# One mask product per score bank for two heads, and the own scores of segment 0 moved into their usual step

## The edit

In every unit the first pair of heads no longer has a mask product of its own: its score products announce it, and after the score products of the second pair one product per bank adds the mask to both heads of that bank, 256 columns in two stretches. The second pair's score products no longer start a new accumulation group. In VectorE's program the own scores and the window maxima of segment 0 go from ahead of the loop into step 2 of it, and the moments of rows of segments 2 and 3 go ahead of the block mean. Nothing else of the program changes: the halves of keys and values are made where they were.

```diff
--- before.py
+++ after.py
@@ -1280,11 +1280,16 @@
                         n = (g + 1) * P
                         for h in range(2 * pair, 2 * pair + 2):
                             rows = slice(h * DH, (h + 1) * DH)
-                            nc.tensor.matmul(score(u, h), qT[rows, a, t * P:(t + 1) * P], k_mean[rows, seg // G % 2, a, 0:n],
-                                             start=True, stop=False)
-                        for h in range(2 * pair, 2 * pair + 2):
-                            last = nc.tensor.matmul(score(u, h)[:, g * P:n], identb[:], maskb[:, 0:P], start=False, stop=True)
-                        last.then_inc(first_pair if pair == 0 else s_ready, 1)
+                            last = nc.tensor.matmul(score(u, h), qT[rows, a, t * P:(t + 1) * P], k_mean[rows, seg // G % 2, a, 0:n],
+                                                    start=pair == 0, stop=False)
+                        if pair == 0:
+                            last.then_inc(first_pair, 1)
+                        else:
+                            for b in range(2):
+                                masked = ps[:, b, :].rearrange("p (k x) -> p k x", k=PAIRS)[:, :, g * P:n]
+                                last = nc.tensor.matmul(masked, identb[:], maskb[:, 0:PAIRS * P].rearrange("p (k x) -> p k x", k=PAIRS),
+                                                        start=False, stop=True)
+                            last.then_inc(s_ready, 1)
 
                     def score_pairs(u):
                         for pair in range(PAIRS):
@@ -1910,12 +1915,10 @@
                         nc.vector.tensor_tensor(share[:, some], pick0[:, some], pick1[:, some], ALU.add).then_inc(share_ready, 1)
                         dve.wait_ge(share_ready, m + 1)
 
+                    for k in range(G, GROUPS):
+                        moments(dve, xa, slots_of(k), slots_of(k), R * NORMS.index(("head", k)))
                     block_mean(0)
                     largest(0)
-                    own_scores(0, range(3))
-                    window_max(0, 0)
-                    for k in range(G, GROUPS):
-                        moments(dve, xa, slots_of(k), slots_of(k), R * NORMS.index(("head", k)))
 
                     for s in range(UNITS + 4):
                         now = s < UNITS
@@ -1942,7 +1945,7 @@
                         if now:
                             if q in (2, 3):
                                 low_part(dve, nc.vector, seg, q - 2, low_ready)
-                            if q == 2 and seg:
+                            if q == 2:
                                 own_scores(seg, range(3))
                                 window_max(seg, 0)
                             if q == 4:
```

## The program it belongs to

```python
def nsa(x, Wq, Wk, Wv, Wg, Wo):
    ...
    kc = kb.mean(3)                       # mean key of each block of 4 tokens
    vc = vb.mean(3)
    sc = jnp.einsum('bhsd,bhnd->bhsn', q, kc) * scale
    blk_end = jnp.arange(nb) * C + (C - 1)
    cmask = blk_end[None, :] <= t[:, None]
    pc = msoftmax(sc, cmask[None, None])
    oc = jnp.einsum('bhsn,bhnd->bhsd', pc, vc)
    own = t // C
    not_own = jnp.arange(nb)[None, :] != own[:, None]
    sel_scores = jnp.where(not_own[None, None], pc, -1.0)
    top_idx = jax.lax.top_k(sel_scores, NSEL - 1)[1]
    ...                                   # exact attention over the own and the best block
    sf = jnp.einsum('bhsd,bhskd->bhsk', q, sk) * scale
    pf = msoftmax(sf, fmask)
    of = jnp.einsum('bhsk,bhskd->bhsd', pf, sv)
    ...                                   # and over a window of the token and the one before it
    sw = jnp.einsum('bhsd,bhsjd->bhsj', q, kw) * scale
    pw = msoftmax(sw, (wpos >= 0)[None, None])
    ow = jnp.einsum('bhsj,bhsjd->bhsd', pw, vw)
    g = jax.nn.sigmoid(x @ Wg).reshape(b, s, 3, H).transpose(0, 3, 1, 2)
    o = g[..., 0:1] * oc + g[..., 1:2] * of + g[..., 2:3] * ow
    return o.transpose(0, 2, 1, 3).reshape(b, s, H * DH) @ Wo
```

## The kernel as it stood

| what | value |
|---|---|
| median of 3 runs | 1216.5 us (1216.21 to 1217.02) |
| profiled execution, slowest core's own time | 1213.64 us |
| span of the profiled core (core 2) | 1211.8 us |
| spans of the 8 cores | 1203.8 to 1211.8 us |
| busy: PE, DVE, ACT, POOL | 86%, 76%, 63%, 54% |
| chain that ended last: PE, DVE, ACT, issue | 42%, 29%, 11%, 5% |
| mask products (L1286): records, weight load, product in the records | 512, median 98 ns, median 229 ns |
| score products (L1283): records | 1024 |
| own scores and window maxima of segment 0 ahead of the loop, VectorE, seven instructions | 0.42 + 0.69 + 0.42 + 0.42 + 0.22 + 0.17 + 0.16 = 2.50 us |
| granted TensorE clock by slice of 30 us, first eight slices | 9 8 7 7 6 9 9 9 tenths |

### One profiled run, no edit

How to read it: one execution, slowest core, us unless ns; L and a number is a source line. 1 busy time by engine, 2 the same in 40 slices (tenths; PEclk the granted TensorE clock), 3 DMA queues, 4 the chain that set the end, 5 groups by cost and what they waited for, 6 DMA issues and landing times.

```text
span 1211.8 us, 22954 instructions; the slowest of 8 cores (1203.8 to 1211.8 us)
## 1 busy us (share of the span) xinstructions
PE 1045.8 (86%) x7652; PEld 739.8 (61%) x7652; DVE 916.8 (76%) x1801; ACT 761.1 (63%) x2365; POOL 651.9 (54%) x1072
## 2 busy tenths in 40 slices
PE   2866589989998999889988998899899988996798
PEld 1634456656676667666765666667566766664566
DVE  2462288888888888878887887888888777788586
ACT  2331477776777677667766767677777665763233
POOL 1211155666657575766758575665757567465210
PEclk9877699998998999899998999899999897997899
DMA  4000000000000000000000000000000000002000
GB/s 120 18 1 18 9 1 10 2 9 2 9 1 10 6 23 2 9 2 9 2 9 2 28 2 9 2 9 1 10 7 4 1 10 1 10 1 71 1 19 18
DMA packets 8034, 14.53 MB, mean 12 GB/s; under 512 B 1208, under 2 KB 3968, under 8 KB 7792
## 3 DMA queue, kind: packets, MB, share of 16 engines
q1 hardware_dynamic: 7920, 13.08, 3.4%
HBM read 6.80 MB, written 2.10 MB: 7 GB/s over the span
## 4 chain that ended last, share of the span: by engine, by line
PE 42%; DVE 29%; ACT 11%; issue 5%; POOL 2%; DMA 1%; DVEq 0%; ACTq 0%; POOLq 0%
PE ps L1317 7%; PE ps L1283 5%; DVE neg_max L1724 5%; DVE o_tok L1796 5%; ACT e_tok L1103 5%; DVE hot L1733 4%; PE ps L1346 4%; PE ps L1248 3%; DVE lg L1747 3%; DVE prod L1741 3%; PE ps L1286 2%; PE ps L1220 2%; PE ps L1361 2%; PE ps L1439 2%; PE ps L1243 2%
## 5 line engine op out<-in xcount | busy, mean ns | idle before, releaser
L1103 ACT ACTIVATE e_tok<-ps,neg_max 128x128 f32<-128x128 f32 (+1 forms) x384 | 157.1, 423 | 136.8 <-DVE neg_max L1724 135.9
L1317 PE MATMUL ps<-kv_part,hot 128*128 128x256 f32 x1280 | 212.2, 309 | 5.3 <-DVE prod L1741 5.3
L1317 PEld LDWEIGHTS ps<-kv_part,hot 128*128 128x128 f32 x1280 | 175.8, 194 | 25.9 <-issue 17.9
L1733 DVE TENSOR_SCALAR hot<-ps,e_top 128x512 bf16<-128x512 f32 x192 | 137.2, 737 | 40.2 <-ACT e_blk L1040 34.5
L1283 PE MATMUL ps<-k_mean,big_a 32*128 32x256 f32 (+1 forms) x1024 | 157.8, 385 | 6.0 <-ACT e_tok L1103 5.4
L971 POOL TENSOR_TENSOR terms<-v_sel,pt 128x512 f32<-128x512 f32 x126 | 143.2, 1201 | 4.9
L1741 DVE TENSOR_TENSOR prod<-ps,qs 128x512 f32<-128x512 f32 x128 | 87.8, 686 | 76.2 <-ACT v_sel L1160 75.8
L1796 DVE TENSOR_REDUCE o_tok<-terms 128x256 f32<-128x1792 f32 (+1 forms) x64 | 141.5, 2211 | 0.5 <-POOL terms L1502 0.4
L1040 ACT ACTIVATE e_blk<-ps 128x512 f32<-128x512 f32 x192 | 116.3, 631 | 28.9 <-PE ps L1346 27.1
L1346 PE MATMUL ps<-const,e_tok 128*128 128x128 f32 x768 | 121.0, 281 | 1.8 <-ACT pv_t L1040 1.2
L1283 PEld LDWEIGHTS ps<-k_mean,big_a 32*128 32x128 f32 x1024 | 79.9, 190 | 57.5 <-issue 44.8
(11 more groups left out here) (239 smaller groups left out, 2330.0 us busy)
## 6 DMA issues: line engine op xcount, KB each, us to landing
kv_prev<-kv SPq DMA_DIRECT2D x16, 254.0 KB
w<-nsa_w SPq DMA_DIRECT2D x1, 1050.0 KB
w<-nsa_w SPq DMA_DIRECT2D x2, 525.0 KB, 3.7
kv<-x SPq DMA_DIRECT2D x2, 512.0 KB, 6.9
x_store<-v_sel SPq DMA_DIRECT2D x2, 512.0 KB, 2.7
own_prod<-moe_w SPq DMA_DIRECT2D x2, 512.0 KB, 4.9
qs<-x_store SPq DMA_DIRECT2D x2, 512.0 KB, 4.7
out<-kv SPq DMA_DIRECT2D x4, 256.0 KB, 2.1
```

The source lines that it names most:

```text
L1103: nc.scalar.activation(e_tok[:, s % 2, h, 0:n], score(s, h), ACT.Exp, bias=max_of(s)[:, h:h + 1], accum_out=sums[:, t, 0, a * HC + h:a * H ...
L1317: last = nc.tensor.matmul(dst, one, kv_part[:, c, part, a * HC + h, :], start=(c == 0 and part == 0), stop=(c == g and part == PARTS - 1))
L1733: nc.vector.tensor_scalar(hot0[:, c, :], x_bank(("e", u, c)), e_top[:, 0:1], None, ALU.is_ge).then_inc(hot0_ready, 1)
```

## Measured

Change in run time: -0.72%.

The kernel after takes 1208.17 us (median of 4 runs, 1207.48 to 1209.96), the kernel before 1216.76 us (4 runs). The ratio is 0.9928 with a 95% interval of 0.9908 to 0.9948, a gain of 8.6 us. Executions in which the cores of one die lose several per cent of their clock are left out of every ratio here, and a ratio is not the plain quotient of the medians printed beside it. The forecast was 1198.5 us with a range from 1191 us, so the direction held and the size did not: 18 us were forecast, and the time lies 1.2 us above the range.

A forecast was written before the change was run, and what follows sets the result against it. At the loop's start VectorE waits for the previous keys' transfer and other engines for its mark; in the loop TensorE leads, in places by little. 1216.5 - 11 (start) - 7 (mask products) = 1198.5 us, range 1191 to 1207 us.

The forecast's parts named there:

- The failed step is the mask products: In each loop unit, two 256-column products replace four, cutting TensorE work by 0.15 to 0.22 us; 7 us counted.
- The start, forecast at 11 us: At the loop's start: 10.0 us for the earlier mark plus 2.5 us of clock minus 1.5 us for own scores.
- the earlier mark: At the loop's start, VectorE marks the first best block at about 130.6 us instead of 140.56 us, 10.0 us earlier.
- 1.5 us for the own scores: In step 2, own scores of 2.5 us meet 1.10 us of VectorE idle time, costing about 1.5 us.
- The clock that the pause was thought to cost: At the loop's start, the first gather after the pause takes 3.54 us; full clock there gives back 2 to 3 us.
- The share of the chain: In the loop, mask products hold 2% of the chain, 24 of 1212 us; halving gives at most 12 us, 7 counted.
- The strongest way to a slower time: In the loop, 256 strided two-head mask products each stall TensorE 0.2 us or more, ending near 1225 us.

## Review

### Why the forecast was right in its direction and wrong in its size

**The main cause of the gain is the start of the loop.** Before, VectorE waited for a transfer of 13 us ahead of the loop, and the other engines waited for its first mark of a best block. With that wait moved into the loop, and the mask products left as they were, the kernel took 0.9898 of the time before (0.9862 to 0.9934). With the mask products changed and the wait left, it took 1.0008 (0.9985 to 1.0031). The whole change measures 0.9928 (0.9908 to 0.9948), 8.6 us.

**The failed step is the mask products, forecast at 7 us.** The forecast counted 0.44 us for four products in a unit, took 0.22 to 0.3 us for two of twice the width, and concluded that a unit's work on TensorE falls by 0.15 to 0.22 us. The merged pair takes 0.33 us, and the transposes that now follow the first pair's scores rise from 0.44 to 0.59 us. In the chain the stretch from the first scores to the end of the masks is 1.72 us before and 1.75 us after, so there was nothing to pass on to the time. The reason is what the 0.22 us of a pair were made of. Four products of 128 columns at one place took 0.33 us, as two of 256 columns did, and a pair took 0.22 us: half of the pair's price, 0.11 us, is columns, which merging keeps, and the other half is paid once by whatever 128-row product comes first behind the 32-row score products, since its weights are not loaded under them. Without any mask product the bearer was the next one: 1.05 us for 0.86 us. The number of such changes per unit is two in both kernels.

The size of this price speaks for a weight load, and against some fixed cost of the change from 32 rows to 128. It is 0.11, 0.15 and 0.19 us for the mask, the transposes and that next product, and one weight load of these three takes a median of 0.098, 0.140 and 0.190 us in the trace before.

The Trainium skill, TensorE: Matmul & The Clock Gate, section "Step-by-step: what each phase is for", says that TensorE pulls a weight load ahead of running matmuls if the row groups do not conflict or if the load goes to the background buffer. The trace agrees in part: behind products of 128 rows the transposes' load starts 0.16 us ahead of its own products, and behind the 32-row scores it does not start ahead at all. Why the background buffer does not serve there, no run here shows.

**The start, forecast at 11 us.** The forecast took 10.0 us for the earlier mark. Counted from the first transposes of the layers it came 10.1 us earlier on the slowest core, 11.1 us on core 0 and up to 11.8 us on others. It took off 1.5 us for the own scores, which now stand between VectorE's first and second product with the queries, because VectorE had only 1.10 us of idle time there for 2.50 us of work. In the trace after that idle time is gone, and the lead shrinks by 1.25 us between these two products (median of the cores; 0.8 to 1.7 us). By unit 8 the kernel after leads by 10.0 us in the medians of the cores, and by 7.8 us on core 2, its slowest; 11 were forecast.

**The clock that the pause was thought to cost came back in part, and was lost again.** The forecast added 2.5 us, since the first gather ran at the lower clock after TensorE's pause of 10.27 us. The pause fell away and the gather stayed slow, 3.54 us before and 3.40 us after, in the timelines of core 2. There TensorE was thinly fed at this place: it waits 1.67 us for the exponentials ahead of the second scores, the granted clock falls inside that wait, and from 138 to 147 us it has a mean of 0.62. From the mark to the first product with the queries core 2 needs 10.68 us before and 10.62 us after. But on five of the eight cores this distance fell by 1.3 to 1.7 us, and the time at the lower clock within it from 9.6 us or more to 3.4 us. Then the clock took its part: between units 2 and 4 seven of the eight cores ran 6.8 us at the lower level after, none or 3.4 us before, and the lead shrank there by some 1.25 us (12.70 us for 11.44 us). On core 0 the sum closes: 11.1 + 1.3 - 1.25 - 1.25 = 9.9 us, measured 10.0. So the term was worth about zero in the balance. A row that runs at the lower clock behind a pause does not show that the pause was what held it there.

**The share of the chain was not a share to be won.** The forecast took the masks' 2% of the chain, 24 us, halved it and took part of that. The share was real, but half of it was an exposed load that went over to the next group in the chain, whose share rose from 4% to 5%.

**What remains of the difference.** 18 us were forecast and 8.6 measured. Seven were the masks and 2.5 the clock at the start. In the profiles the median lead of 10.0 us at unit 8 shrinks to 6.9 us at unit 127, and this goes with the clock: 81.9 us of that stretch ran at the lower level after, 76.8 us before. With the mask change alone it was 85.3 us, with the move alone 78.5 us, at 899.7 and 897.1 us for the stretch. Brought to the same time at the lower level, the four stretches lie within 1 us of each other. So the mask change may itself cost some 3 us of clock. That is not shown: it is one execution of each, and the cores of the kernel before alone spread from 893.8 to 903.0 us.

The strongest way to a slower time that was named, a strided product that stalls TensorE, did not come: the two-stretch product costs what its columns cost in two products. Its price was not worked out rightly either: 256 stalls of 0.2 us are 51 us, which on top of the forecast is near 1250 us if all of it lay on the path, and the 1225 us that were named need half of it there.

### What to carry to other kernels

Split a short instruction's price into what goes with its size and what its neighbours make it pay before counting on merging it; a run with the same columns in more instructions at the same place gives both. Where products with few rows alternate with products with all rows, count the changes between them, since each exposed a weight load of 0.11 to 0.19 us here, whichever product stood there. And look at the first pass of a pipelined loop for itself: a wait for a transfer that no longer shows in the chain once it was moved into the loop had held the first mark back by 10 to 12 us, and a change of order removed it, at a price of 1.25 us.

### What the runs showed of the hardware that was not expected

Leaving 256 mask products out made the kernel slower than with them (ratio to before 0.9994, against 0.9928), though TensorE had 0.14 us less to do in a unit. The time at the lower clock in units 8 to 127 rose from 81.9 to 110.9 us, and the mean granted clock fell to 0.911 to 0.927, from 0.929 to 0.936. The Trainium skill, TensorE: Matmul & The Clock Gate, section "What's actually happening", says that the clock gate follows how busy TensorE has lately been. The direction of the trace agrees. So this kernel, whose TensorE is almost full, lost by taking work from it. What exactly tipped the clock in each place was not tried, and the values changed too, since later blocks were no longer hidden; the two are not separated.

The start of the layers within an execution also spread: 108.4 to 110.2 us on all cores of the profile before, but 109.2 to 116.6 us in the kernel after, and in the same two groups, near 109 and near 115 us, with the move alone and with the mask change alone. It comes from the convolution, which is the same program in all of them, and it decides in part which core is the slowest. The traces show what differs: TensorE runs there at the lower pace for longer. The same two products in the kernel after, on core 0 and on core 2:

```profile
29.44 0.70 PE L532 MATMUL ps<-hn_head,kv 128*128 128x256 f32 x2
...
30.07 1.22 PE L532 MATMUL ps<-hn_head,kv 128*128 128x256 f32 x2
```

The first clock record of a trace, a rise to the full level, stands at 28.2 us on core 0 and at 51.0 us on core 2. In the six profiles 16 of 48 cores have it near 50 us, and these are the 16 whose layers begin at 114.9 us or later; the other 32 have it at 25.8 to 29.6 us, and their layers begin by 111.2 us. The granted clock that a profile prints starts with that record: it says 1.00 for core 2 from 27 to 51 us, where the products ran at the slower pace. Why some cores rise later, no run here shows.
